# Residue evaluation: the first product by 32x32 tiles for four images at once, on waves copied to all row groups through memory

## What was changed

The coefficients are reordered once into `by_image`: partition group r (32 partitions) holds image r of a set of four, and for every diagonal block g a 32x32 weight, plus its negated imaginary part. For each channel the waves e1 are written to memory (`put`) and read back four times (`copy`), so that every partition group holds all four blocks of e1 side by side (`e1_all`). The first product then takes four images at once, with 48 matmuls of the program on 32x32 tiles of the array (16 with 512 columns, 32 with 256 columns), in place of eight on the whole array. ScalarE copies it in two halves of 1024 columns. Each PSUM tile has four banks where it had two. The waves are prepared two channels ahead, the third component of e1 is no longer computed, and e2 has four buffers. The second product, the addition, the statistics, loads and stores are computed as before, in this order on each engine:

```diff
@@ -1194,24 +1194,49 @@
 
 
     nc, ins = net.nc, net.ins
+    DEEP = 4
+    SETS = IMAGES // GROUP
+    BLOCK = KP // GROUP
     with ExitStack() as local:
...
-        e1, e2 = net.sb(local, "e1", [P, 2, 3, COLS]), net.sb(local, "e2", [P, 2, 2, COLS])
-        tmp = net.sb(local, "tmp", [P, 2, 2, COLS])
+        e1, e2 = net.sb(local, "e1", [P, 2, 2, COLS]), net.sb(local, "e2", [P, DEEP, 2, COLS])
+        e1_all = net.sb(local, "e1_all", [P, 2, GROUP, BANK])
+        by_image = net.sb(local, "by_image", [P, 3, SETS, GROUP, BLOCK])
+        tmp = net.sb(local, "tmp", [P, SETS, GROUP, 2, COLS])
         xin, xout = net.sb(local, "xin", [P, 2, IMAGES, BANK]), net.sb(local, "xout", [P, 2, IMAGES, BANK])
         part = net.sb(local, "part", [P, IMAGES * 6])
         half_pi = net.sb(local, "half_pi", [P, 1])
-        t_ps, o_ps = net.ps(local, "t_ps", [P, 2, BANK]), net.ps(local, "o_ps", [P, 2, BANK])
-        consts, angles, sines, grown, waves, t_ready, t_kept, o_ready, summed, measured = (net.sem(local, k) for k in (
-            "consts", "angles", "sines", "grown", "waves", "t_ready", "t_kept", "o_ready", "summed", "measured"))
+        t_ps, o_ps = net.ps(local, "t_ps", [P, GROUP, BANK]), net.ps(local, "o_ps", [P, GROUP, BANK])
+        consts, angles, sines, grown, waves, t_ready, t_kept, o_ready, summed, turned = (net.sem(local, k) for k in (
+            "consts", "angles", "sines", "grown", "waves", "t_ready", "t_kept", "o_ready", "summed", "turned"))
+        signed = net.sem(local, "signed")
         loaded = [net.sem(local, f"loaded{j}") for j in range(2)]
         stored = [net.sem(local, f"stored{j}") for j in range(2)]
+        put_done = [net.sem(local, f"put_done{j}") for j in range(2)]
+        bounced = nc.dram_tensor("e1_bounced", [2, P, BANK], F32).ap()
+        copied = [net.sem(local, f"copied{j}") for j in range(2)]
         block = local.enter_context(nc.Block())
-        PAIRS = CH // 2
-
-        PREPARED, COMBINED = 1, 6
+        ROUNDS = CH // DEEP
+        COPIES = 16 * GROUP
+
+        def quad(g):
+            return slice(QUAD * g, QUAD * g + QUAD)
+
+        def staged(*steps):
+
+            stages = []
+            for j in range(DEEP):
+                for ahead, step in steps:
+                    own = (j + ahead - 2) % DEEP
+                    lag = (1 if j + ahead < 2 else 0)
+                    stages.append((lag, lambda t, own=own, step=step: step(t, own)))
+            return stages
+
+        def turn(t, j):
+
+            return 2 * t + j // 2
 
         def rows_of(tensor, a, i):
             return tensor[:, a // GROUP, CH * (a % GROUP) + i, :].rearrange("r (z n) -> r z n", n=2 * COLS)
@@ -1221,20 +1246,36 @@
...
+            for r in range(GROUP):
+                for g in range(GROUP):
+                    for part_ in range(2):
+                        sp.dma_start(by_image[quad(r), part_, :, g, :],
+                                     coef[quad(g), r::GROUP, part_, quad(g)]).then_inc(turned, 16)
 
             def load(t, j):
-                wait_past(sp, summed, IMAGES * (2 * (t - 1) + j + 1))
+                wait_past(sp, summed, IMAGES * (DEEP * t + j - 1))
                 for a in range(IMAGES):
-                    sp.dma_start(xin[:, j, a, :], rows_of(source, a, 2 * t + j)).then_inc(loaded[j], 16)
-
-            def store(t, j):
-                for a in range(IMAGES):
-                    sp.wait_ge(summed, IMAGES * (2 * t + j) + a + 1)
-                    sp.dma_start(rows_of(target, a, 2 * t + j), xout[:, j, a, :]).then_inc(stored[j], 16)
-            pipeline(sp, PAIRS, [(1, lambda t: store(t, 0)), (0, lambda t: load(t, 0)),
-                                 (1, lambda t: store(t, 1)), (0, lambda t: load(t, 1))])
+                    sp.dma_start(xin[:, j % 2, a, :], rows_of(source, a, DEEP * t + j)).then_inc(loaded[j % 2], 16)
+
+            def put(t, j):
+                sp.wait_ge(waves, DEEP * t + j + 1)
+                sp.dma_start(bounced[j % 2], e1[:, j % 2].rearrange("p z n -> p (z n)")).then_inc(put_done[j % 2], 16)
+
+            def copy(t, j):
+                wait_both(sp, put_done[j % 2], 16 * (turn(t, j) + 1), t_ready, SETS * (DEEP * t + j - 1))
+                for r in range(GROUP):
+                    sp.dma_start(e1_all[quad(r), j % 2], bounced[j % 2].rearrange("(g p) n -> p g n", g=GROUP)).then_inc(
+                        copied[j % 2], 16)
+
+            def store(images):
+                def step(t, j):
+                    for a in images:
+                        sp.wait_ge(summed, IMAGES * (DEEP * t + j) + a + 1)
+                        sp.dma_start(rows_of(target, a, DEEP * t + j), xout[:, j % 2, a, :]).then_inc(stored[j % 2], 16)
+                return step
+            pipeline(sp, ROUNDS, staged((0, store(range(0, 5))), (2, put), (0, store(range(5, IMAGES))), (2, copy), (2, load)))
             for j in range(2):
-                sp.wait_ge(stored[j], 16 * IMAGES * PAIRS)
+                sp.wait_ge(stored[j], 16 * IMAGES * CH // 2)
 
         @block.scalar
         def _(act):
@@ -1242,42 +1283,39 @@
             act.wait_ge(consts, 48)
 
             def growth(t, j):
-                i = 2 * t + j
+                i = DEEP * t + j
                 wait_past(act, waves, i)
...
             def waves_of(t, j):
-                i = 2 * t + j
-                act.wait_ge(angles, i + 1)
+                act.wait_ge(angles, DEEP * t + j + 1)
                 s.activation(sine[:], ang[:], ACT.Sin)
                 s.activation(cosine[:], turns[:], ACT.Sin, bias=half_pi[:, 0:1], scale=-1.0).then_inc(sines, 1)
 
...
+            def keep(group):
+                def step(t, j):
+                    n = SETS * (DEEP * t + j) + group
                     act.wait_ge(t_ready, n + 1)
-                    wait_past(act, o_ready, n - 1)
-                    s.copy(tmp[:, a % 2].rearrange("p z n -> p (z n)"), t_ps[:, a % 2, :]).then_inc(t_kept, 1)
-            stages = []
-            for j in range(2):
-
-                lag, other = 1 - j, 1 - j
-                stages += [(1, lambda t, j=j: keep(t, j, range(0, 2))), (lag, lambda t, j=other: growth(t, j)),
-                           (1, lambda t, j=j: keep(t, j, range(2, 5))), (lag, lambda t, j=other: waves_of(t, j)),
-                           (1, lambda t, j=j: keep(t, j, range(5, IMAGES)))]
-            pipeline(act, PAIRS, stages)
+                    wait_past(act, o_ready, GROUP * (n - 1))
+                    for h in range(2):
+                        s.copy(tmp[:, group, 2 * h:2 * h + 2].rearrange("p a z n -> p (a z n)"),
+                               t_ps[:, 2 * h:2 * h + 2].rearrange("p a n -> p (a n)")).then_inc(t_kept, 1)
+                return step
+            pipeline(act, ROUNDS, staged((0, keep(1)), (2, growth), (2, waves_of), (1, keep(0))))
 
         @block.vector
         def _(dve):
             v = nc.vector
             v.memset(half_pi[:], 0.5 * np.pi)
             v.drain()
+            dve.wait_ge(turned, 16 * 2 * GROUP * GROUP)
+            v.tensor_scalar(by_image[:, 2], by_image[:, 1], -1.0, None, ALU.mult).then_inc(signed, 1)
             dve.wait_ge(consts, 48)
 
             def prepare(t, j):
-                i = 2 * t + j
+                i = DEEP * t + j
                 wait_past(dve, sines, i)
...
             def combine(t, j):
-                i = 2 * t + j
+                i = DEEP * t + j
                 dve.wait_ge(sines, i + 1)
                 dve.wait_ge(grown, i + 1)
-                wait_past(dve, o_ready, IMAGES * (i - 1))
-                v.tensor_tensor(e1[:, j, 1, :], grow[:, 0, :], cosine[:, 0, :], ALU.mult)
-                v.tensor_tensor(e1[:, j, 2, :], grow[:, 0, :], sine[:, 0, :], ALU.mult)
-                v.scalar_tensor_tensor(e1[:, j, 0, :], grow[:, 0, :], -1.0, sine[:, 0, :], ALU.mult, ALU.mult)
+                wait_past(dve, copied[j % 2], COPIES * turn(t, j))
+                wait_past(dve, o_ready, IMAGES * (i - 3))
+                v.tensor_tensor(e1[:, j % 2, 0, :], grow[:, 0, :], cosine[:, 0, :], ALU.mult)
+                v.tensor_tensor(e1[:, j % 2, 1, :], grow[:, 0, :], sine[:, 0, :], ALU.mult)
                 v.tensor_tensor(e2[:, j, 0, :], grow[:, 1, :], cosine[:, 1, :], ALU.mult)
                 v.scalar_tensor_tensor(e2[:, j, 1, :], grow[:, 1, :], -1.0, sine[:, 1, :], ALU.mult, ALU.mult).then_inc(waves, 1)
 
...
+            def add(images):
+                def step(t, j):
+                    if images[0] == 0:
+                        dve.wait_ge(loaded[j % 2], 16 * IMAGES * (turn(t, j) + 1))
+                        wait_past(dve, stored[j % 2], 16 * IMAGES * turn(t, j))
+                    for a in images:
+                        dve.wait_ge(o_ready, IMAGES * (DEEP * t + j) + a + 1)
+                        v.scalar_tensor_tensor(xout[:, j % 2, a, :], o_ps[:, a % GROUP, :], 1.0 / (SUB * SUB), xin[:, j % 2, a, :],
```

(73 more changed lines are left out.)

## The computation

```python
e1 = jnp.exp(wp1[:, :, :, None] * zy[None, None, None, :])   # b,i,p,z
e2 = jnp.exp(wp2[:, :, :, None] * zx[None, None, None, :])   # b,i,q,x
tmp = jnp.einsum('abpq,bipz->abqiz', res1, e1)               # first product
x1 = jnp.real(jnp.einsum('abqiz,biqx->aizx', tmp, e2))       # second product
return x1 / (Sx * Sy)
...
x = x + _L1_conv_ref(_gn(x), ...)
```

## Baseline

| what | before |
| --- | --- |
| measured time, median of three | 11742.85 us |
| profiled execution: its time, its span | 11756.04 us, 11754.3 us |
| busy over the span | PE 80%, DVE 80%, ACT 71%, POOL 3% |
| this stage: first and last matmul of the first product (L1343, L1345) | 4034.0 us to 4914.4 us, 32 channels |
| DMA in the stage, 4200 to 4900 us | 105.69 MB, 151 GB/s |
| stores and loads of an image, issue to landing | 2.4 us and 4.3 us |
| ScalarE's wait for the first product (L1262 for L1345) | 585.4 us, 256 times |
| VectorE's wait for the second product (L1315 for L1355) | 293.3 us, 194 times |

### Profiler output for the unedited kernel

The page is one execution under the profiler, slowest core; times in us unless marked ns, Lnnn a source line. Parts: engine busy times, 40 slices in busy tenths (PEclk is TensorE's granted clock), DMA queues, the critical chain, the costliest instruction groups (busy, mean ns, idle before and its releaser), DMA issues. The chain is left out here.

```text
span 11754.3 us, 361509 instructions
## 1 busy us (share of the span) xinstructions
PE 9447.6 (80%) x152226; PEld 4753.9 (40%) x152226; DVE 9406.4 (80%) x10971; ACT 8384.4 (71%) x5579; POOL 298.1 (3%) x132
## 2 busy tenths in 40 slices
PE   0989799976658799778888888888888888888788
PEld 0333333334426666533333333333333333333444
DVE  6777656667776666589999999999999998998777
ACT  0555455545521233289999999999999999998777
POOL 0000000000005400000000000000000000000000
PEclk9999899988878899889999999999999999999899
DMA  7999799976632244355555555555555555554565
GB/s 278 253 255 259 201 256 261 265 211 269 270 133 72 84 154 149 115 105 108 106 109 103 109 103 107 105 107 107 104 109 103 109 102 103 109 103 88 168 185 174
DMA packets 1165471, 1795.84 MB, mean 153 GB/s; under 512 B 124832, under 2 KB 929824, under 8 KB 1094048
## 3 DMA queue, kind: packets, MB, share of 16 engines
q1 hardware_dynamic: 1164320, 1777.49, 60.2%
HBM read 701.15 MB, written 402.65 MB: 94 GB/s over the span
## 5 line engine op out<-in xcount | busy, mean ns | idle before, releaser
L1902 DVE SCALAR_TENSOR_TENSOR grown_ex<-ratio,ex 128x2048 f32<-128x2048 f32 x1024 | 2331.3, 2286 | 196.1 <-issue 77.9
L1780 ACT ACTIVATE ex<-ex 128x2048 f32<-128x2048 f32 x1024 | 1925.2, 1898 | 4.1
L2035 PE MATMUL out<-ex,kan_basis 32*32 32x512 f32 x32768 | 1442.9, 650 | 570.3 <-DVE z L1884 292.3
L2035 PE MATMUL out<-grown_ex,kan_basis 32*32 32x512 f32 x32768 | 1570.6, 644 | 58.8 <-DVE grown_ex L1902 55.1
L556 PE MATMUL conv<-uc,w 128*32 128x512 f32 x12288 | 1447.5, 597 | 14.8 <-DMA uc<-u 14.7
L1776 ACT ACTIVATE ex<-kin,offset 128x2048 f32<-128x2048 f32 x512 | 1016.5, 1993 | 127.8 <-PE out L2035 113.8
L463 ACT ACTIVATE v<-conv,cb 128x512 f32<-128x512 f32 x512 | 351.7, 687 | 920.1 <-PE conv L556 547.2
L2035 PEld LDWEIGHTS out<-grown_ex,kan_basis 32*32 32x32 f32 x32768 | 545.9, 107 | 685.1 <-issue 596.2
L2035 PEld LDWEIGHTS out<-ex,kan_basis 32*32 32x32 f32 x32768 | 394.5, 106 | 1043.8 <-issue 978.8
L556 PEld LDWEIGHTS conv<-uc,w 128*32 128x32 f32 x12288 | 460.0, 109 | 756.3 <-issue 649.0
L2154 DVE TENSOR_TENSOR d<-xt 128x2313 f32<-128x2313 f32 (+2 forms) x256 | 620.9, 2494 | 173.3 <-PE acc L2211 173.0
(11 more groups left out here) (284 smaller groups left out, 17621.8 us busy)
## 6 DMA issues: line engine op xcount, KB each, us to landing
uc<-u SPq DMA_DIRECT2D x2048, 129.0 KB, 3.3
xt<-in_x SPq DMA_DIRECT2D x128, 1024.0 KB, 7.0
t<-v SPq DMA_DIRECT2D x128, 1024.0 KB, 5.9
back_k<-ku SPq DMA_DIRECT2D x1024, 128.0 KB
xt<-in_x SPq DMA_DIRECT2D x32, 2048.0 KB, 7.7
xt<-t SPq DMA_DIRECT2D x64, 1024.0 KB, 6.1
tt<-t SPq DMA_DIRECT2D x64, 1024.0 KB, 10.4
x<-x SPq DMA_DIRECT2D x64, 1024.0 KB, 4.9
```

What stands on the lines that cost most here:

```text
L1780: a.activation(ex[:, j], ex[:, j], ACT.Exp, scale=-1.0).then_inc(exps, 1)
L1902: v.scalar_tensor_tensor(grown_ex[:, j % 2], ratio[:], LARGEST, ex[:, j], ALU.min, ALU.mult).then_inc(grown, 1)
L2035: last = m.matmul(out[rows(i), g, :], k["kan_basis"][rows(g), kind - 1, n, :], base[rows(g), cols(i)], start=(n == 0), stop=(n == BASES - ...
```

## On the chip

New time over old: 0.9837, so faster.

The changed kernel takes 11550.56 us (median of four runs, 11542.63 to 11557.33) against 11741.36 us before: ratio 0.9837, 95% interval 0.982 to 0.9854, 190.8 us less. The predicted time was 11530 us, with a range of 11485 to 11600.

What follows compares the result with a forecast made beforehand. TensorE was taken to bound the changed stage, with VectorE close behind: 27.6 us per channel falling to 20.5 saves 227 us over 32 channels, against some 15 us more start, giving 11530 us, range 11485 to 11600.

Steps and rivals of the forecast that it cites:

- Main cause: Changed stage: TensorE bounds it, 27.6 us per channel, 13.8 of them the first product; afterwards TensorE needs 17.4 to 19.0 us.
- The cost of a set: First product of four images, 96 records: 1.8 us if 256-column records run twice as fast, 2.6 us if they cost as much.
- The time of a channel: Changed stage: 20.5 us, from TensorE at 17.4 to 19.0 and VectorE at about 19, waiting on each other in turns.
- The start: Start of the changed stage: grows by some 15 us for coefficient reorderings, two channels prepared and one trip through memory.
- The trip of the waves through memory: Changed stage: DMA share near 0.75 can stretch a channel to 22 or 23 us; coming late, the trip serialises it at 28.5.
- the likeliest case: Changed stage: channels take 20.5 us, not serialised by the trip through memory; kernel 11530 us, chance of faster 0.94.
- all else stays: Outside the changed stage: no term given; the forecast counted only 227 us saved over 32 channels and some 15 us more start.

## Looking back

### Why the prediction was right, and which steps of it missed

**Main cause: right.** The prediction said that TensorE bounds the stage and that half of its 27.6 us per channel is the first product, 13.8 us, which the small tiles cut to 3.6 to 5.2 us. It takes 5.0 us. With the product alone put back on the whole array, and all else of the change kept, the stage took 932.1 us against 690.5 us, and its channels 27.8 us against 20.2. The 241.6 us between the two are what the product on 16 tiles brings; against them stands the longer start. The deeper buffers and the earlier preparation alone brought nothing there, where TensorE was busy for the whole window.

So the main cause of the measured 190.8 us is that the first product takes 5.0 us of TensorE per channel instead of 13.8, in a stage that TensorE bounds.

**The cost of a set: inside its bounds, at the upper end.** A set is the first product of four images, 96 matmul records. The prediction put it at 1.8 us if records of 256 columns cost half of those with 512, and at 2.6 us if they cost as much. It took 2.49 us. With 64 records of 512 columns, the same columns in total, it took 2.28 us, so one cannot price a set by records times 27 ns either. What sets these 2.28 us, where 64 records at the rate of the later spline stage would take 1.76, was not found.

**The time of a channel: right in number, partly by luck.** 20.5 us were forecast: up to 19.0 for TensorE, and the rest for two engines of nearly the same length waiting for each other. It was 20.2 us, of which 18.8 (13.8 and 5.0) are TensorE's own work. VectorE did become the second fullest engine (81% busy), but it is no limit: in the kernel with 64 records per set a channel took 19.0 us with TensorE busy throughout. The 1.4 us beyond TensorE's work, 45 us over the stage, are for the most part a term that the prediction did not have: a pause of 2.4 to 2.8 us of TensorE in each round of four channels, released by no semaphore, with shorter ones and slower records around it. With loops of two channels in place of four the pause was gone and the stage 26.8 us shorter, although the jumps back doubled; with four channels per round but fewer instructions it was gone too. So a jump by itself does not cost it. A body of 2048 matmul and weight-load instructions paused, and bodies of 1536, 1024 and 896 did not. The place of the loop has a part in it: with 180 idle instructions ahead of the stage and the same body of 2048, the breaks were 1.2 to 1.7 us. The Trainium skill (Runtime: NRT & Kernel Launch, Instruction fetch mechanics) states that TensorE's instruction memory holds 2048 instructions and is refilled in blocks of 256, and that a taken branch to a target outside of "the current 2-page window" waits for a fetch. The trace agrees with the first number, with 2.57 us at one jump of a body that fills the 2048, but not with a window of two blocks: the bodies of 896 to 1536 instructions are longer than that and jumped without a pause. That the pause is a fetch is argued from this, not shown.

**The start: mis-sized.** 15 us were allowed and 27.4 measured. The prediction allowed them for small reorderings of the coefficients, the preparation of two channels and one trip through memory. The 32 reorderings are issued one behind the other on one queue, 20.54 us in all or 0.64 us each, and VectorE waits 22.93 us for them before it prepares anything.

**The trip of the waves through memory: harmless, as the likeliest case had it.** The DMA share rose to 0.86 at 273 GB/s, more than the 0.75 forecast, but TensorE waited for the copied waves only at the first channel. The prediction feared that full DMA engines stretch a channel to 22 or 23 us, or that the trip comes late for each channel and makes it 28.5 us; neither came.

**The step that missed: all else stays.** The forecast took the rest of the kernel as given. The changed stage saved 211.2 us, almost exactly the forecast 212 (its channels gave 12 us more, its start took 12 us more), but the kernel only 190.8. The spline stage behind it took 5902.5 us instead of 5858.2 and the last stage 796.0 instead of 818.7, with unchanged code. The tensor added in memory is not the cause: added to the kernel before alone, it left 5861.2 us. Idle instructions on TensorE ahead of the changed stage, run while it waits, move these stages: 180 of them lengthened the two by 69.4 us together, and 72 in the kernel with loops of two channels shortened them by 125.8 us. The edit changes nothing behind them but the place of TensorE's later instructions, so this place matters; by what mechanism is not shown. In the last stage 74.5 of 84.9 us were waits of TensorE that nothing released; in the spline stage such waits do not follow the time. Over eight kernels the spline stage took 5858 to 5861 us when TensorE's program had 214 instructions over a multiple of 256, 5901 to 5903 at 164 or 165, and 5941 to 5955 at 37 to 92. This is a pattern of eight kernels and not a tested rule, and the last stage does not keep to it (793 to 796 us and 772 us at 165 and 164, 857 and 813 us at 92 and 89). The other engines' programs have other lengths in those kernels too; whether their place has a part in it was not tested.

### What to carry to other kernels

Where the contraction is block diagonal and TensorE is full, 32x32 tiles for several problems at once are worth a trip of the shared operand through memory: the product fell from 13.8 to 5.0 us per channel, and the trip hid behind two channels of preparation. Count the matmuls and weight loads of a loop body as a size of its own, and look for waits with no releaser once per round: here a body of 2048 paused, and bodies of 1536, 1024 and 896 did not. When a change adds or removes code, compare the untouched stages too before its gain or loss is put down to it: here two of them moved by 126 us together between two kernels that differ in 72 idle instructions, two thirds of what the whole change brought.

### What the runs showed of the hardware that was not expected

- A pause of 2.4 to 2.8 us of TensorE once per round of a loop of 2048 matmul and weight-load instructions, with no semaphore behind it. Behind three of five pauses the granted clock fell to 0.50 for 3.4 us. With a body of 1024 the stage was 26.8 us shorter; with the body of 2048 moved by 180 instructions the breaks were 1.2 to 1.7 us and the clock did not fall.
- 72 idle instructions on TensorE made a kernel of 11634.5 us one of 11507.1 us; 180 made one of 11550.6 us one of 11619.4 us. In the last stage of the first pair, TensorE's waits without a releaser were 149.5 and 75.0 us.
- On 32x32 tiles of the array, 96 matmul records (32 of 512 columns, 64 of 256) took 2.49 us and 64 records of 512 columns 2.28 us, for the same columns in total.
- 32 small transfers on one queue took 0.64 us each to issue, 20.54 us in a row.
